# A fused attention and feed-forward block: row-sum inverses spread by transposes, one subtraction moved from VectorE to GpSimd, and new instruction orders

## The edit

The reciprocal of the row sums is written by VectorE into the tile `inverse`, each value repeated 64 times, and TensorE transposes that tile in two 128x128 transposes. Before, VectorE wrote four reciprocals per partition into a small tile, and TensorE made four matmuls of a broadcast column against the identity. The wait for the last use of the target moves from TensorE to VectorE.

The four subtractions per batch that form the low half of the transposed kv input move from VectorE to GpSimd. The rounding of the projection weights to f16 halves moves from behind the first batch's kv input to the start of pass 0 on ScalarE and VectorE. The orders of all five engines' passes and the list of PSUM banks are rewritten.

```diff
             def spread_inverse(b, k, pair):
-                if at(b, 0) and pair == 0:
-                    pe.wait_ge(sig.wmean_ready, 2)
                 pe.wait_ge(sig.rinv_ready, PAIRS * b + pair + 1)
-                if due(PAIRS * b + pair):
-                    pe.wait_ge(sig.o_scaled, PAIRS * b + pair)
                 for qt in range(TT):
-                    for h in range(2):
-                        mm = nc.tensor.matmul(pv_ps[DH * h:DH * h + DH, S + qt * P:S + (qt + 1) * P],
-                                              rinv[:, pair % 2, qt, h:h + 1].broadcast_to([P, DH]), identf[:, :], start=True, stop=True)
+                    mm = nc.tensor.transpose(pv_ps[:, S + qt * P:S + (qt + 1) * P], inverse[:, qt * P:(qt + 1) * P], identf[:, :])
                 mm.then_inc(sig.inverse_psum, 1)
...
             def sums_inverse(b, k, pair):
                 dve.wait_ge(sig.exp_done, 2 * (UNITS * b + 2 * pair + 2))
-                nc.vector.reciprocal(rinv[:, pair % 2, :, :], psums[:, pair % 2, :, :]).then_inc(sig.rinv_ready, 1)
+                if due(PAIRS * b + pair):
+                    dve.wait_ge(sig.o_scaled, PAIRS * b + pair)
+                nc.vector.reciprocal(inverse[:, :].rearrange("p (g o) -> p g o", o=DH),
+                                     psums[:, pair % 2, :, :].rearrange("p t h -> p (t h)").rearrange("p (g o) -> p g o", o=1).broadcast_to([P, 2 * TT, DH])) \
+                    .then_inc(sig.rinv_ready, 1)
...
-            def kv_lo(b, k, j):
-                dve.wait_ge(sig.kvT_hi, 4 * b + j + 1)
...
+            def kv_lo(b, k, j):
+                pool.wait_ge(sig.kvT_hi, 4 * b + j + 1)
+                part, tok = j % 2, slice(S * (j // 2), S * (j // 2) + S)
+                nc.gpsimd.tensor_tensor(kvT_l[:, 2 * part:2 * part + 2, tok], zT[:, j % 2, :, :], kvT_h[:, 2 * part:2 * part + 2, tok], ALU.subtract) \
+                    .then_inc(sig.kvT_lo, 1)
...
             def iteration(t, par):
-                n, a, c, d, e = (batch(t, par, lag) for lag in (-1, 0, 2, 3, 4))
-                if e:
-                    hidden_scaled(*e, 2)
-                if a:
-                    x_deviation(*a)
-                if e:
-                    hidden_scaled(*e, 3)
-                if c:
-                    x1_deviation(*c)
+                n, a, c, d = (batch(t, par, lag) for lag in (-1, 0, 2, 3))
+                if a:
+                    kv_lo(*a, 0)
+                    kv_lo(*a, 1)
                 if n:
                     ctx_deviation(*n)
+                if a:
+                    kv_lo(*a, 2)
+                    kv_lo(*a, 3)
+                if c:
+                    x1_deviation(*c)
                 if d:
                     hidden_scaled(*d, 0)
                     hidden_scaled(*d, 1)
+                    hidden_scaled(*d, 2)
+                if n:
+                    x_deviation(*n)
+                if d:
+                    hidden_scaled(*d, 3)
```

More of the change, by code:

```diff
@@ L137, in build @@
         psums = sb("psums", [P, 2, TT, 2])
-        rinv = sb("rinv", [P, 2, TT, 2])
         am1, un1, s1, d1 = (sb(n, [P, TT]) for n in ("am1", "un1", "s1", "d1"))
@@ L262, in build @@
         USES = [
[L263 to L272, removed]
+            ("v", 2, 1, 2, sig.v_lo, 4, 3), ("ctxT", 0, 0, 1, sig.zT_ready, 8, 2), ("f1", 4, 3, 0, sig.u_ready, 8, 5),
+            ("ctxT", 1, 0, 1, sig.zT_ready, 8, 4), ("f2", 0, 4, 0, sig.out_ready, 2, 1), ("v", 3, 1, 1, sig.v_lo, 4, 4),
+            ("f1", 5, 3, 2, sig.u_ready, 8, 6), ("xT", 0, 0, 0, sig.zT_ready, 8, 6), ("f1", 6, 3, 2, sig.u_ready, 8, 7),
+            ("f2", 1, 4, 1, sig.out_ready, 2, 2), ("xT", 1, 0, 0, sig.zT_ready, 8, 8), ("wo", 0, 2, 2, sig.x1_ready, 2, 1),
+            ("wo", 1, 2, 1, sig.x1_ready, 2, 2), ("v", 0, 0, 1, sig.v_lo, 4, 1), ("f1", 7, 3, 2, sig.u_ready, 8, 8),
+            ("k", 0, 0, 0, sig.k_ready, 4, 1), ("q", 0, 0, 2, sig.q_ready, 2, 1), ("k", 1, 0, 0, sig.k_ready, 4, 2),
+            ("k", 2, 0, 2, sig.k_ready, 4, 3), ("k", 3, 0, 1, sig.k_ready, 4, 4), ("d1", 0, 2, 2, sig.dq1_ready, 1, 1),
+            ("amax", 0, 3, 2, sig.am2_ready, 1, 1), ("q", 1, 0, 0, sig.q_ready, 2, 2), ("s2", 0, 3, 2, sig.sc2_ready, 1, 1),
+            ("f1", 0, 2, 2, sig.u_ready, 8, 1), ("f1", 1, 2, 0, sig.u_ready, 8, 2), ("v", 1, 0, 1, sig.v_lo, 4, 2),
+            ("f1", 2, 2, 2, sig.u_ready, 8, 3), ("f1", 3, 2, 0, sig.u_ready, 8, 4),
         ]
@@ L390, in iteration @@
                     transpose_probs(*c, 6)
-                    load_residual(*c)
                     transpose_probs(*c, 7)
+                if b:
+                    transpose_probs(*b, 0)
+                if e:
+                    store(*e, 0)
                 if n:
                     load_ctx(*n)
+                if c:
+                    load_residual(*c)
                 if b:
-                    transpose_probs(*b, 0)
                     transpose_probs(*b, 1)
-                    transpose_probs(*b, 2)
-                if e:
-                    store(*e, 0)
-                    store(*e, 1)
                 if n:
@@ L404, in iteration @@
                 if b:
+                    transpose_probs(*b, 2)
                     transpose_probs(*b, 3)
+                if e:
+                    store(*e, 1)
                 if c:
@@ L602, in iteration @@
                 a, b, c, d, e = (batch(t, par, lag) for lag in (0, 1, 2, 3, 4))
+                if b:
+                    sim(*b, 0)
+                    v(*b, 2)
                 if a:
                     ctxT(*a, 0)
-                if b:
-                    sim(*b, 0)
+                if d:
+                    f1(*d, 4)
                 if c:
                     pv(*c, 2)
-                if d:
-                    f1(*d, 3)
-                    f1(*d, 4)
                 if a:
                     ctxT(*a, 1)
-                if d:
-                    f1(*d, 5)
                 if b:
                     sim(*b, 1)
-                    v(*b, 2)
+                if e:
+                    f2(*e, 0)
                 if c:
@@ L622, in iteration @@
                     v(*b, 3)
-                if e:
-                    f2(*e, 0)
+                if d:
+                    f1(*d, 5)
+                if a:
+                    xT(*a, 0)
                 if c:
@@ L628, in iteration @@
                     sim(*b, 2)
+                if d:
+                    f1(*d, 6)
+                if e:
+                    f2(*e, 1)
+                if b:
+                    spread_inverse(*b, 0)
                 if a:
-                    xT(*a, 0)
+                    xT(*a, 1)
                 if b:
                     sim(*b, 3)
[L633 to L640, removed]
                 if c:
                     wo(*c, 0)
-                if a:
-                    xT(*a, 1)
-                if c:
                     wo(*c, 1)
                 if b:
-                    sim(*b, 4)
                     pv(*b, 0)
@@ L651, in iteration @@
                     v(*a, 0)
+                if b:
+                    sim(*b, 4)
+                if d:
+                    f1(*d, 7)
+                if a:
                     k(*a, 0)
+                    q(*a, 0)
+                    k(*a, 1)
+                    k(*a, 2)
                 if b:
+                    sim(*b, 5)
                     spread_inverse(*b, 1)
                 if a:
[L656 to L661, removed]
+                    k(*a, 3)
                 if c:
                     first_units(*c)
-                    f1(*c, 0)
+                if b:
+                    pv(*b, 1)
                 if d:
                     amax(*d)
-                if b:
-                    pv(*b, 1)
-                    sim(*b, 6)
+                if a:
+                    q(*a, 1)
                 if d:
                     second_scales(*d)
+                if b:
+                    sim(*b, 6)
                 if c:
+                    f1(*c, 0)
                     f1(*c, 1)
-                    f1(*c, 2)
-                if a:
-                    v(*a, 1)
                 if b:
@@ L679, in iteration @@
                 if a:
-                    k(*a, 3)
-                    q(*a, 1)
+                    v(*a, 1)
+                if c:
+                    f1(*c, 2)
                 if b:
                     spread_inverse(*b, 2)
+                if c:
+                    f1(*c, 3)
             iterations(pe, iteration, weights)
@@ L703, in projections_hi, with feed_forward_loads @@
                     o += n
+            def feed_forward_loads():
                 act.dma_start(w1b.rearrange("p (c d) -> p c d", c=CT // 2),
@@ L715, in weights @@
                     act.wait_ge(sig.affine_ready, 1)
+                    projections_hi()
             def exp(b, k, s):
@@ L763, in kv_hi @@
                 if at(b, 0) and j == 3:
-                    projections_hi()
+                    feed_forward_loads()
                     act.wait_ge(sig.w1b_loaded, 16)
```

(227 more changed lines are left out.)

## What the kernel has to compute

```python
xn, ln = layernorm(ctx), layernorm(layernorm(x))       # per token
q = ln @ Wq
k, v = split(concat([xn, ln]) @ Wkv)                    # 512 keys per batch
attn = softmax(q k^T / scale, axis=-1)                  # per head, 256 x 512
x = x + tanh(g_xattn) * ((attn @ v) @ Wout)
h = silu(depthwise_conv3(bit_linear(layernorm(x), w1))) # quantised activations, ternary weights
x = x + tanh(g_ffn) * bit_linear(h, w2)
```

## The kernel as it stood

| | |
|---|---|
| time, median of 3 (lowest, highest) | 2335.74 us (2333.19, 2337.49) |
| profiled execution: its own time, its span | 2334.82 us, 2333.0 us |
| TensorE matmul busy | 2157.5 us, 92% |
| VectorE busy | 2124.3 us, 91% |
| ScalarE busy | 1772.6 us, 76% |
| GpSimd busy | 488.9 us, 21% |
| mean busy share of the DMA engines between 600 and 1800 us | 43% |
| chain that ended last | TensorE 67%, VectorE 16%, issue 5% |

### Profiler output for the unedited kernel

One profiled execution on the slowest core, in us unless ns is written; L12 is line 12 of the kernel. 1 busy time (PEld: TensorE's weight loads), 2 busy tenths in 40 slices (PEclk: granted clock), 3 DMA queues, 4 the chain that ended last, 5 costly groups with the idle time before them and its releaser, 6 DMA issues.

```text
span 2333.0 us, 44280 instructions
## 1 busy us (share of the span) xinstructions
PE 2157.5 (92%) x14408; PEld 1196.6 (51%) x14408; DVE 2124.3 (91%) x3437; ACT 1772.6 (76%) x3306; POOL 488.9 (21%) x528
## 2 busy tenths in 40 slices
PE   3889999999999999999999999999999999999754
PEld 1445555555555555555555555555555555555431
DVE  3477999999999999999999999999999999999976
ACT  4647888887878888787888888788887888888631
POOL 1500222112122211212222112122211212221121
PEclk9899999999999999999999999999999999999976
DMA  6234344444444344435444443444344434443410
GB/s 237 70 72 104 88 95 96 106 103 97 91 107 104 80 113 99 103 81 115 96 91 102 105 106 93 94 106 102 85 108 97 109 79 114 96 105 69 95 41 18
DMA packets 612595, 225.76 MB, mean 97 GB/s; under 512 B 575456, under 2 KB 575456, under 8 KB 611808
## 3 DMA queue, kind: packets, MB, share of 16 engines
q1 hardware_dynamic: 609712, 214.00, 39.9%
q10 hardware_dynamic: 2608, 8.39, 1.0%
HBM read 62.96 MB, written 16.78 MB: 34 GB/s over the span
## 4 chain that ended last, share of the span: by engine, by line
PE 67%; DVE 16%; issue 5%; ACT 1%; DVEq 0%; DMA 0%; POOL 0%; ACTq 0%; SPq 0%; POOLq 0%
PE gen L422 11%; PE gen L424 10%; PE gen L423 10%; PE gen L598 10%; PE sim_ps L482 9%; PE gen L590 6%; PE pv_ps L507 6%; DVE late L1088 3%; DVE late L1103 2%; PE pv_ps L493 2%; DVE probs L1023 2%; PE gen L517 2%; DVE late L1107 1%; DVE nmax L1018 1%; DVE late L1097 1%
## 5 line engine op out<-in xcount | busy, mean ns | idle before, releaser
L1317 POOL TENSOR_TENSOR late<-late,sc 128x1024 f32<-128x1024 f32 x126 | 312.1, 2499 | 512.2 <-ACT sc L811 512.2
L721 ACT ACTIVATE sim_ps<-sim_ps,nmax 128x512 f32<-128x512 f32 x512 | 338.0, 661 | 78.8 <-DVE nmax L1018 78.4
L1018 DVE TENSOR_REDUCE nmax<-sim_ps 128x2 f32<-128x1024 f32 x256 | 311.2, 1216 | 34.0 <-PE sim_ps L482 32.7
L1023 DVE SCALAR_TENSOR_TENSOR probs<-sim_ps,probs 128x1024 f16<-128x1024 f32 x256 | 311.0, 1215 | 15.0 <-ACT probs L728 10.7
L800 ACT ACTIVATE late<-late,cb,cw 128x256 f32<-128x256 f32 x512 | 275.4, 596 | 45.1 <-DVE late L1097 25.7
L482 PE MATMUL sim_ps<-k,q 64*128 64x512 f32 x1024 | 294.9, 653 | 15.2 <-DVE probs L1023 15.2
L590 PE MATMUL gen<-xqT,wT 128*128 128x256 bf16 x2048 | 261.9, 277 | 36.1 <-DVE late L1097 26.1
L728 ACT ACTIVATE probs<-sim_ps 128x1024 f16<-128x1024 f32 x256 | 262.3, 1025 | 7.6 <-DMA pT<-probs 0.6
L1289 POOL TENSOR_SCALAR nve<-nmv 128x2 f32<-128x2 f32 x32 | 6.2, 193 | 1185.8 <-DVE nmv L1001 1185.8
L598 PE MATMUL gen<-wT,late 128*128 128x512 bf16 x1024 | 237.4, 386 | 14.0 <-DVE late L1088 7.9
L590 PEld LDWEIGHTS gen<-xqT,wT 128*128 128x128 bf16 x2048 | 195.6, 99 | 103.6 <-issue 47.9
(11 more groups left out here) (126 smaller groups left out, 4055.4 us busy)
## 6 DMA issues: line engine op xcount, KB each, us to landing
cin<-in_ctx SPq DMA_DIRECT2D x32, 512.0 KB, 4.1
xin<-in_x SPq DMA_DIRECT2D x32, 512.0 KB, 5.2
late<-in_x SPq DMA_DIRECT2D x32, 512.0 KB, 4.6
out<-late SPq DMA_DIRECT2D x64, 256.0 KB, 2.6
late<-in_L_ffn_w ACTq DMA_DIRECT2D x1, 4096.0 KB, 17.8
pT<-probs SPq DMA_TRANSPOSE x256, 3.8
wT<-in_L_xattn_Wkv SPq DMA_DIRECT2D x1, 2048.0 KB, 12.1
late<-in_L_ffn_w ACTq DMA_DIRECT2D x1, 2048.0 KB, 8.5
```

The costliest lines, as they stand in the source:

```text
L721: nc.scalar.activation(sim_ps[:, s % 2, h, :], sim_ps[:, s % 2, h, :], ACT.Exp, bias=nmax[:, s % 2, h:h + 1], accum_out=psums[:, s // 2 % ...
L1018: nc.vector.tensor_reduce(nmax[:, s % 2, :], sim_ps[:, s % 2, :, :], AX.X, ALU.max, negate=True).then_inc(sig.max_ready, 1)
L1023: nc.vector.scalar_tensor_tensor(low, sim_ps[:, s % 2, :, :].rearrange("p h n -> p (h n)"), P_SC, high, ALU.mult, ALU.subtract) \
L1317: nc.gpsimd.tensor_tensor(part, part, sc2[:, :].rearrange("p (o n) -> p o n", o=1).broadcast_to([P, 4, S]), ALU.mult) \
```

## Measured

Slower: a run takes 6.5% more time than it did.

The changed kernel takes 2486.89 us, the median of 4 runs (2485.61 to 2489.05), against 2336.61 us before: 6.5% slower, ratio 1.0651, 95% interval 1.0637 to 1.0664. The forecast was 2300 us. In the rows, PE stands for TensorE's matmuls, PEld for its weight loads, DVE for VectorE, ACT for ScalarE and POOL for GpSimd.

The account below looks back on a forecast made before the run. TensorE was taken to bound the kernel, VectorE just behind. With both at 98% of a pass at best, a pass of about 65.5 us saves 1.2 us, 40 us over some 33 passes, less a few: 2300 us, range 2270 to 2338.

Parts of the forecast that it names:

- the price of the wide reciprocal: VectorE's four 256-element reciprocals a pass, priced at 0.41 us per 256-element operation, were to add at most 1.6 us.
- VectorE ends near 64.3 us a pass: VectorE's work after subtractions leave and reciprocals and contention come: no better than before, level with TensorE's 63.8 us.
- TensorE saves 1.4 us a pass: On TensorE, column spreads of 2.63 us a pass give way to 8 transposes of 1.26 us, on the binding engine.
- GpSimd's contention: Moved subtractions take about 4.7 us of GpSimd; a quarter of that lost to VectorE is 1.2 us a pass.
- The way to end slower that the forecast named: GpSimd's subtractions cost VectorE 3.3 us a pass; pass 67.7 us, kernel 2370 us; slower by over 0.2%: chance 0.13.
- Less a few for new orders whose waits I can't see: Across the engines' rewritten orders, unseen waits were to take a few us off the 40 us gain.

## Afterwards

### Why the prediction was wrong

**What made the kernel slower.** The main cause is the reciprocal written 64 times over. VectorE computes all 256 reciprocals, and one such instruction takes 1744 ns where the 4-element one took 161. That is 6.3 us more in every pass of the loop, on an engine that was already busy for 96% of it; a pass went from 67.4 to 71.5 us. Back to the 4-element reciprocal with a copy that repeats it, everything else as changed, the kernel took 2339.5 us instead of 2486.9; the new spread alone in the old kernel took 2481.4 us instead of about 2336. The second cause is an order: GpSimd's one-time rounding of the feed-forward weights stood in front of two of the moved subtractions (those that form the low half of the transposed kv input) of the second batch, and TensorE waited 30.6 us for them once. With the rounding behind them the changed kernel took 2454.5 us. With both mended it took 2308.9 us.

**The step that failed: the price of the wide reciprocal.** The forecast priced the reciprocal of 256 elements by a 256-element subtraction, 0.41 us, and so "at most 1.6 us" for the four of a pass. That took the elements as the measure and not the operation; no row showed a reciprocal of more than four elements, so "at most" had nothing under it. Four took 7.0 us and added 6.3 net of the small ones. From the 4-element reciprocal in the same orders (169 ns, in the kernel with the copy) and the 256-element one the cost of one element is (1744 - 169) / 252 = 6.25 ns, while two maxima from PSUM in the changed kernel's trace, of 256 and of 1024 elements (415 and 1209 ns), give 1.03 ns. The reciprocal is six times slower per element. At 4 elements that hid in a fixed cost: in the kernel before, 161 ns for the reciprocal against 169 ns for a clamp and multiply of two elements. The Trainium skill ("VectorE: DVE Perf Modes", section "First, the fixed hardware budget") says that the reciprocal is an iterative divide with a repeat count of 8. The trace shows about six times the time per element of a maximum; what the repeat count does no run here shows.

**"VectorE ends near 64.3 us a pass", level with TensorE.** The forecast added up VectorE's work in a pass: the subtractions off, the reciprocals and some contention on. By its busy share and the steady pass it went from 0.964 x 67.4 = 64.9 to 0.977 x 71.5 = 69.8 us. The sum that the forecast made was of the right form: corrected by 4.7 us, the difference between 6.3 and the 1.6 that it allowed, its 64.3 becomes 69.0 and, at its 98% busy, its pass 70.4. That is 3.7 us more than the 66.7 from which it started, over 33 passes 122 us, and so 2458 us; with the weight rounding out of the way the changed kernel took 2454.5. (The starts of the passes give 67.4 us for a pass before and not 66.7; the difference hardly matters to the sum.)

**TensorE saves 1.4 us a pass.** Somewhat too much, and worth nothing while VectorE sets the pass. The forecast priced the new transposes by others in the old kernel, 0.158 us each; in the changed kernel these took 0.20 each, 1.6 us a pass where the column spreads had taken 2.6, so the spread itself saved 1.0. In the kernel with both mended, TensorE's whole busy time is 0.969 x 66.6 = 64.5 us a pass, where it was 0.979 x 67.4 = 65.9.

**GpSimd's contention, forecast at 1.2 us a pass.** This term was VectorE's loss to GpSimd's new subtractions, set at a quarter of their time by a guess. In the changed kernel VectorE's 64.9 us less 2.7 for the subtractions and plus 6.3 for the reciprocals would be 68.5; it worked 69.8, so 1.3 came back, and the guess was close. With the subtractions alone moved, in the old orders, 1.9 of the 2.7 us came back. Rows of the changed kernel show such a collision, in the timeline of GpSimd and of VectorE:

```profile
1061.45 2.45 POOL L1315 TENSOR_TENSOR kvT_l<-zT,kvT_h 128x512 f16<-128x512 f32 x2
```

```profile
1062.24 1.94 DVE L1108 SCALAR_TENSOR_TENSOR late<-late,cw 128x256 f32<-128x256 f32 x2
1064.10 0.87 DVE L1112 SCALAR_TENSOR_TENSOR late<-late,cw 128x256 f32<-128x256 f32 x2
```

Two convolution taps take 1.94 us beside GpSimd, and two of the same size 0.87 after it has ended. On the mean the taps of the changed kernel are no longer than before (539 and 479 ns against 543 and 476), since before some of them met GpSimd's older work, the scaling of the hidden values, and now some meet the subtractions instead; the time that came back stands mostly in the rounding of the hidden values, 1288 ns against 928 four times a pass, which now meets that scaling more often. What the subtractions cost and what the new orders of the older work cost are not told apart by a run. The Trainium skill ("SBUF — State Buffer", section "Who interferes with whom") says that a VectorE instruction with two SBUF inputs contends with a GpSimd instruction that reads SBUF; the trace agrees. The way to end slower that the forecast named, 3.3 us a pass lost to this and 2370 us, did not happen: it forecast the right direction for another reason.

**"Less a few for new orders whose waits I can't see."** One of these waits could be seen. GpSimd's new order was in the diff, and the rounding inside the third batch's context deviation could be read in the code: eight operations on 4096 elements each. In the trace it cost a single wait of 30.6 us, and moving it gave back 32. In the steady state the new orders did no visible harm: mended in both places, the kernel is 29 us faster than the kernel before that ran beside it, near the 36 that were forecast, though of a kernel that spreads by another instruction. What the orders gain or cost by themselves no run shows.

### What to carry to other kernels

Price an instruction by its own operation per element, not by another one of the same size; where the trace has it only at a handful of elements, its fixed cost hides the rate, and the range has to be wide. Compute a costly function once per value and repeat the result with a copy: here 169 + 387 ns did the work of 1744. When work moves to another engine's in-order stream, look for one-time work in that stream too: it may stand in front of the moved instruction in the fill, even if every steady pass has room.

### What the runs showed of the hardware

Between 4 and 256 elements per partition the f32 reciprocal on VectorE costs 6.25 ns for each further element, six times the 1.03 ns of a maximum. Moving 2.7 us a pass of subtractions from VectorE to GpSimd relieved VectorE by 0.8 us only, in the old orders, most of the rest being lost in its convolution taps (543 and 476 ns became 602 and 521). VectorE's rounding of 1024 hidden values, which has a single input tensor, depends on its neighbours on GpSimd as well: in the changed kernel, between 600 and 1800 us, the 32 that ran beside GpSimd's scaling averaged 1930 ns and the other 34 averaged 683. Operations that read PSUM kept their time: the 1024-element maximum took 1215 ns before and 1209 after.
